# Chunk attention of one transformer stage: a round loop with per-head masks replaced by one unrolled program with masks for groups of four heads

## The diff under test

The rounds are replaced by one unrolled block, without barriers between tiles; its order is a list of slots on each engine. The norms of all tiles come first. Heads fall into four groups of four (head // 4 for the queries, head % 4 for keys and values). ScalarE writes four scaled and masked copies of the queries of four tiles, GpSimd one masked copy of the keys for each of four heads, and a tile's scores are 16 products of 128 columns in place of 4 of 512. The values are computed once for each 32 partitions and masked by VectorE. TensorE turns the probabilities in four transposes, and the context is 16 products of 32 columns that land turned and need no sum over heads. The scaling of the probabilities and the addition to X move to GpSimd. The chunk means are taken after all tiles. The attention over the means is changed in the same way, and the masks come from one new table.

```diff
+    GROUPS = TILES // GROUP
+    SCORE_BANKS, TURN_BANK, VALUE_BANK, CONTEXT_BANKS, GROUP_BANKS = (0, 1), 2, 3, (4, 5), (6, 7)
...
+        wl, wg = sb("wl", [P, 4, DIM]), sb("wg", [P, 4, DIM])
+        masks = sb("masks", [P, 4 + 4 + QUADS + DIM + 2 * DIM])
+        quad_mask, group_scale = masks[:, 0:4], masks[:, 4:8]
+        mean4, block_mask = masks[:, 8:8 + QUADS], masks[:, 12:12 + DIM]
+        pair_mask = masks[:, 12 + DIM:12 + 3 * DIM]
...
+        stats, mv = sb("stats", [P, TILES, 6]), sb("mv", [P, TILES, 2])
+        var, rstd, tmp = sb("var", [P, TILES]), sb("rstd", [P, TILES]), sb("tmp", [P, 2, TILES])
+        xl, chunk = sb("xl", [P, TILES, DIM]), sb("chunk", [P, TILES, DIM])
+        xlT, kT = sb("xlT", [P, 2, GROUP * P]), sb("kT", [P, 2, GROUP * P])
+        qexp = sb("qexp", [P, 2, 4, GROUP * P])
+        kexp, vblk = sb("kexp", [P, 2, QUADS, 4, CH]), sb("vblk", [P, 4, QUADS, DIM])
+        mx, den, rden = sb("mx", [P, H]), sb("den", [P, H]), sb("rden", [P, 2, H])
+        e, eT, ctxT = sb("e", [P, 2, H, CH]), sb("eT", [P, 2, 4, P]), sb("ctxT", [P, 2, P])
...
-        def round_of(t, new, score, mix):
...
+        SLOTS = range(-6, TILES + 2)
...
+                def turn_rows(g):
+                    pe.wait_ge(S["xl_ready"], g + 1)
+                    if g >= 2:
+                        pe.wait_ge(S["k_ready"], g - 1)
+                    for i in range(GROUP):
+                        mm = pe.transpose(ps[:, GROUP_BANKS[g % 2], P * i:P * i + P], xl[:, GROUP * g + i, :], ident)
+                    mm.then_inc(S["xT_ps"], 1)
+                def project_q(g):
+                    pe.wait_ge(S["xT_ready"], g + 1)
+                    pe.matmul(ps[:, GROUP_BANKS[g % 2], :], wl[:, 0, :], xlT[:, g % 2, :], start=True, stop=True)\
+                        .then_inc(S["q_ps"], 1)
+                def project_k(g):
+                    pe.wait_ge(S["q_ready"], g + 1)
+                    pe.matmul(ps[:, GROUP_BANKS[g % 2], :], wl[:, 1, :], xlT[:, g % 2, :], start=True, stop=True)\
+                        .then_inc(S["k_ps"], 1)
+                def project_values(t):
+                    g, i = t // GROUP, t % GROUP
+                    pe.wait_ge(S["xT_ready"], g + 1)
+                    if t:
+                        pe.wait_ge(S["vblk_ready"], t)
+                    for j in range(QUADS):
+                        first = P * i + CH * j
+                        for c in range(4):
+                            mm = pe.matmul(ps[CH * c:CH * c + CH, VALUE_BANK, DIM * j:DIM * j + DIM],
+                                           xlT[:, g % 2, first:first + CH], wl[:, 2, :], start=True, stop=True)
+                    mm.then_inc(S["v_ps"], 1)
+                def scores(t):
+                    g, i = t // GROUP, t % GROUP
+                    pe.wait_ge(S["q_ready"], g + 1)
+                    pe.wait_ge(S["kexp_ready"], t + 1)
+                    if t >= 2:
+                        pe.wait_ge(S["shifted"], t - 1)
+                    for quarter in range(4):
+                        for j in range(QUADS):
+                            first = P * i + CH * j
+                            mm = pe.matmul(ps[CH * j:CH * j + CH, SCORE_BANKS[t % 2], P * quarter:P * quarter + P],
+                                           qexp[:, g % 2, quarter, first:first + CH],
+                                           kexp[:, t % 2, j].rearrange("p h k -> p (h k)"), start=True, stop=True)
+                    mm.then_inc(S["scores_ps"], 1)
+                def turn_probs(t):
+                    pe.wait_ge(S["probs_ready"], t + 1)
+                    if t:
+                        pe.wait_ge(S["turned"], t)
+                    for c in range(4):
+                        mm = pe.transpose(ps[:, TURN_BANK, P * c:P * c + P],
+                                          e[:, t % 2, 4 * c:4 * c + 4, :].rearrange("p h k -> p (h k)"), ident)
+                    mm.then_inc(S["turned_ps"], 1)
+                def context(t):
+                    pe.wait_ge(S["turned"], t + 1)
+                    pe.wait_ge(S["vblk_ready"], t + 1)
+                    if t >= 2:
+                        pe.wait_ge(S["chunk_ready"], t - 1)
+                    for j in range(QUADS):
+                        own = slice(CH * j, CH * j + CH)
+                        for c in range(4):
+                            quarter = slice(CH * c, CH * c + CH)
+                            mm = pe.matmul(ps[quarter, CONTEXT_BANKS[t % 2], own], vblk[:, t % 4, j, quarter],
+                                           eT[:, t % 2, c, own], start=True, stop=True)
+                    mm.then_inc(S["ctx_ps"], 1)
+                def rows_out(t):
+                    pe.wait_ge(S["ctx_ready"], t + 1)
+                    pe.matmul(ps[:, CONTEXT_BANKS[t % 2], 256:256 + DIM], ctxT[:, t % 2, :], wl[:, 3, :],
+                              start=True, stop=True).then_inc(S["y_ps"], 1)
+                def sums(t):
+                    pe.wait_ge(S["chunk_ready"], t + 1)
+                    return pe.matmul(ps[:, GROUP_BANKS[0], QUADS * t:QUADS * t + QUADS], chunk[:, t, :], mean4,
+                                     start=True, stop=True)
+                pe.wait_ge(S["weights_loaded"], 5 * 16)
+                for n in SLOTS:
+                    if valid(n - 2):
+                        context(n - 2)
+                    if group_at(n + 6) is not None:
+                        turn_rows(group_at(n + 6))
+                    if group_at(n + 5) is not None:
+                        project_q(group_at(n + 5))
+                    if group_at(n + 4) is not None:
+                        project_k(group_at(n + 4))
+                    if valid(n - 2):
+                        rows_out(n - 2)
+                    if valid(n - 1):
+                        turn_probs(n - 1)
+                    if valid(n + 2):
+                        project_values(n + 2)
+                    if valid(n + 1):
+                        scores(n + 1)
...
+                for t in range(TILES):
+                    mm = sums(t)
+                mm.then_inc(G["sums_ps"], 1)
+                pe.wait_ge(S["spread_loaded"], 5 * 16)
+                pe.wait_ge(G["sums_ready"], 1)
+                pe.matmul(ps[:, 0, 0:NCH], wg[:, 0, :], sumT[:, 0, :], start=True, stop=True)
+                pe.matmul(ps[:, 1, 0:NCH], wg[:, 1, :], sumT[:, 0, :], start=True, stop=True)
+                pe.matmul(ps[:, 3, 0:DIM], sumT[:].rearrange("p r n -> p (r n)"), wg[:, 2, :], start=True, stop=True)
+                pe.transpose(ps[0:NCH, 2, 0:P], sumT[:, 0, :], ident).then_inc(G["proj_ps"], 1)
+                pe.wait_ge(G["gq_ready"], 1)
+                pe.wait_ge(G["gk_ready"], 1)
                 for b in range(2):
+                    for half in range(2):
+                        mm = pe.matmul(ps[64 * half:64 * half + 64, 4, 256 * b:256 * b + 256], gq[:, 2 * half + b, :],
+                                       gk[:].rearrange("p h k -> p (h k)"), start=True, stop=True)
+                mm.then_inc(G["gscores_ps"], 1)
+                pe.wait_ge(G["gprobs"], 1)
+                for c in range(4):
+                    mm = pe.transpose(ps[:, 5, P * c:P * c + P], ge[:, 2 * c:2 * c + 2, :].rearrange("p h k -> p (h k)"),
+                                      ident)
+                mm.then_inc(G["gturned_ps"], 1)
+                pe.wait_ge(G["gturned"], 1)
+                pe.wait_ge(G["gv_ready"], 1)
+                for pair in range(2):
+                    for quarter in range(4):
+                        half, b = quarter // 2, quarter % 2
+                        mm = pe.matmul(ps[32 * quarter:32 * quarter + 32, 6, 0:NCH],
+                                       gv[:, pair, 32 * quarter:32 * quarter + 32], geT[:, 2 * b + pair, half, :],
+                                       start=pair == 0, stop=pair == 1)
+                mm.then_inc(G["gctx_ps"], 1)
+                pe.wait_ge(G["gctx_ready"], 1)
+                pe.matmul(ps[0:NCH, 7, 0:DIM], gctxT[:], wg[:, 3, :], start=True, stop=True).then_inc(G["gout_ps"], 1)
+                pe.wait_ge(G["gout_ready"], 1)
+                for t in range(TILES):
+                    mm = pe.matmul(ps[:, t // 4, P * (t % 4):P * (t % 4) + DIM], spread[:, P * t:P * t + P], gout[:],
+                                   start=True, stop=True)
+                    if t % 4 == 3:
+                        mm.then_inc(G["spread_ps"], 1)
...
+                def spread_queries(g):
+                    act.wait_ge(S["q_ps"], g + 1)
+                    if g >= 2:
+                        act.wait_ge(S["scores_ps"], GROUP * (g - 1))
+                    for c in range(4):
+                        ins = act.activation(qexp[:, g % 2, c, :], ps[:, GROUP_BANKS[g % 2], :], ACT.Copy,
+                                             scale=group_scale[:, c:c + 1])
+                    ins.then_inc(S["q_ready"], 1)
...
+                def keep_context(t):
```

(178 more changed lines are left out.)

102 lines of the change are left out of this document (24 added, 78 removed).

## What the kernel has to compute

```python
# x = x + chunk_attention(layernorm(x)); 64 chunks of 32 tokens, 16 heads of 8 values
def _mha_residual(x, Wq, Wk, Wv, Wo, num_heads):
    q = (x @ Wq).reshape(*lead, S, num_heads, hd)
    k = (x @ Wk).reshape(*lead, S, num_heads, hd)
    v = (x @ Wv).reshape(*lead, S, num_heads, hd)
    scores = jnp.einsum('...qhe,...khe->...hqk', q, k) * scale
    attn = jax.nn.softmax(scores, axis=-1)
    ctx = jnp.einsum('...hqk,...khe->...qhe', attn, v)
    ctx = ctx.reshape(*lead, S, D)
    return x + ctx @ Wo
chunks = x.reshape(B, nC, CHUNK, D)
chunks = _mha_residual(chunks, Wq_l, Wk_l, Wv_l, Wo_l, NUM_HEADS)
summaries = chunks.mean(axis=2)
global_ctx = _mha_residual(summaries, Wq_g, Wk_g, Wv_g, Wo_g, NUM_HEADS)
enhanced = chunks + global_ctx[:, :, None, :]
```

## Baseline

| | before |
|---|---|
| measured, median of 3 runs | 4176.59 us (4173.04 to 4177.93) |
| the profiled execution's own time, its span | 4173.57 us, 4171.8 us |
| mean granted TensorE clock | 0.908 |
| busy share of the span: TensorE, VectorE, ScalarE, GpSimd | 84%, 66%, 43%, 37% |

### Profiler output for the unedited kernel

One profiled execution on the slowest core, in us unless ns is written; L12 is line 12 of the kernel. 1 busy time (PEld: TensorE's weight loads), 2 busy tenths in 40 slices (PEclk: granted clock), 3 DMA queues, 4 the chain that ended last, 5 costly groups with the idle time before them and its releaser, 6 DMA issues. The chain is left out here.

```text
span 4171.8 us, 59847 instructions
## 1 busy us (share of the span) xinstructions
PE 3505.7 (84%) x22189; PEld 2135.3 (51%) x22189; DVE 2748.3 (66%) x5121; ACT 1813.8 (43%) x3243; POOL 1525.3 (37%) x981
## 2 busy tenths in 40 slices
PE   6999999999634532379984999999999999988997
PEld 4787877877511221257772333333333333335776
DVE  4556565565458755577775677677767776757776
ACT  2343444443200001079981333333333333337997
POOL 1211212111000000056650655565565556656664
PEclk9999999999755555689996999999999999999999
DMA  2000000000010000000001000000000000010000
GB/s 86 1 1 1 1 1 1 1 1 1 5 43 0 0 6 0 8 34 2 2 2 35 1 1 1 1 1 1 1 1 1 1 1 1 1 41 1 2 2 12
DMA packets 22047, 31.16 MB, mean 7 GB/s; under 512 B 8866, under 2 KB 18508, under 8 KB 20300
## 3 DMA queue, kind: packets, MB, share of 16 engines
q1 hardware_dynamic: 21772, 27.46, 2.2%
HBM read 26.40 MB, written 1.05 MB: 7 GB/s over the span
## 5 line engine op out<-in xcount | busy, mean ns | idle before, releaser
L2763 POOL TENSOR_TENSOR global_acc_pool<-global_acc_pool,global_probs 128x1024 f32<-128x1024 f32 x320 | 776.3, 2426 | 470.8 <-ACT global_probs L2716 454.0
L2716 ACT ACTIVATE global_probs<-global_ps 128x1024 f32<-128x1024 f32 x512 | 524.7, 1025 | 884.0 <-PE global_ps L2589 823.0
L2811 DVE TENSOR_REDUCE global_part<-global_ps 128x2 f32<-128x1024 f32 x512 | 624.5, 1220 | 430.6 <-PE global_ps L2571 430.5
L2589 PE MATMUL global_ps<-global_q,global_k 64*128 64x512 f32 x2048 | 523.0, 589 | 0.0
L2600 PE MATMUL global_ps<-global_probs,global_v 128*64 128x512 f32 x2048 | 495.7, 605 | 0.0
L2571 PE MATMUL global_ps<-global_khh,global_qhh 64*128 64x512 f32 x1024 | 325.1, 632 | 35.7 <-DVE global_part L2811 33.7
L992 DVE COPY_PREDICATED delta_Y<-delta_tri,delta_ps 128x512 f32<-128x512 uint32 x192 | 140.2, 730 | 290.9 <-PE delta_ps L531 290.9
L2587 PE MATMUL global_ps<-global_mrow,global_first 64*128 64x512 f32 x1024 | 323.9, 629 | 0.0
L898 POOL TENSOR_TENSOR delta_gm<-C_tile,delta_g 128x1024 f32<-128x1024 f32 x16 | 30.3, 1896 | 715.8 <-PE delta_ps L451 685.7
L2600 PEld LDWEIGHTS global_ps<-global_probs,global_v 128*64 128x64 f32 x2048 | 124.3, 136 | 282.5 <-issue 161.4
L2571 PEld LDWEIGHTS global_ps<-global_khh,global_qhh 64*128 64x128 f32 x1024 | 98.0, 188 | 322.9 <-DVE global_part L2811 259.2
(11 more groups left out here) (595 smaller groups left out, 7094.8 us busy)
## 6 DMA issues: line engine op xcount, KB each, us to landing
delta_cw<-in_conv_taps SPq DMA_DIRECT2D x4, 1024.0 KB, 11.1
local_tab<-in_rot_tables SPq DMA_DIRECT2D x2, 2048.0 KB, 12.0
local_tab<-in_rot_tables SPq DMA_DIRECT2D x2, 1536.0 KB, 7.6
localw_wqkv<-in_L_ffn_wqkv SPq DMA_DIRECT2D x2, 768.0 KB
delta_wqkvz<-in_L_attn_a_W_qkvz SPq DMA_DIRECT2D x1, 1024.0 KB, 5.8
local_tab<-in_rot_tables SPq DMA_DIRECT2D x2, 512.0 KB, 4.1
global_cos<-in_rope_cos SPq DMA_DIRECT2D x2, 512.0 KB, 10.4
global_sin<-in_rope_sin SPq DMA_DIRECT2D x2, 512.0 KB, 11.9
```

The costliest lines, as they stand in the source:

```text
L2589: mm = pe.matmul(ps[:, 2 * (at % 2) + s, :], k2[own, group_of(u) % 2, P * k:P * k + P], q[own, u % 3, :], start=False, stop=True)
L2716: act.activation(probs[:, at % RING, :], ps[:, 2 * (at % 2):2 * (at % 2) + 2, :].rearrange("p b n -> p (b n)"), ACT.Exp).then_inc(S["probs ...
L2763: ins = eng.tensor_tensor(sums[:, u % 2, :], sums[:, u % 2, :], probs[:, at % RING, :], ALU.add)
L2811: dve.tensor_reduce(part[:, u % 2, r % SLOTS, :], ps[:, 5:7, :], X_AXIS, ALU.max)\
```

## Expected

TensorE was taken to bound the new tile; slots of 93 us, fill 21 and tail about 28 made a 142 us stage. With the likeliest cut put at 197 us, the forecast was 3980 us, range 3950 to 4025.

## Measured

| | before | after |
|---|---|---|
| measured median | 4176.68 us (4173.04 to 4177.93) | 3948.65 us (3940.43 to 3951.86) |
| profiled execution, its span | 4173.57 us, 4171.8 us | 3940.43 us, 3938.6 us |
| mean granted TensorE clock | 0.908 | 0.941 |
| the stage, first load to the next stage's first load | 353.9 us | 121.7 us |

The spans of the two profiled executions differ by 233.2 us and the stage alone lost 232.2 of them, so the rest of the kernel did not gain.

The account below looks back on a forecast made before the run.

Parts of the forecast that it names:

- VectorE bounds the old rounds: Old stage of 354 us: VectorE sets a closed round of 19.0 us, being busy for 231 of 300 us.
- The clock: TensorE's clock in the stage: granted 0.50 in the old rounds, expected to rise because TensorE then hardly pauses.
- the clock will lag: Reason for putting the stage's likeliest saving at 197 us, where the high clock gave 212 and the low one 165.
- the likeliest cut: Time expected to leave the stage: 197 us, between 212 us at the high clock and 165 at the low one.
- TensorE bounds the new tile: New tile: TensorE needs 8 us at the low clock, VectorE about 3.5, GpSimd at least 2.5, ScalarE about 2.4.
- The time of a tile: New stage: 8 us a tile at the low clock, 5.3 at the high one; about 17.5 slots are 93 us.
- Fill and tail: New stage's start and end: fill 21 us, tail about 28 us with the chunk means put in it.
- The way to the other side: Column groups of 128-column instructions do not run side by side: tile about 20 us, stage 373, kernel 4196; slower 0.03.

## Review

### Why the time fell by more than was forecast

The forecast was 3980 us with a range of 3950 to 4025; the kernel took 3948.65 us, down from 4176.68. Its steps:

**VectorE bounds the old rounds: right, and it is the main cause of the outcome.** The change takes masked copies for all 16 heads off VectorE (two products of 2048 elements per partition and a strided sum, 8.15 us of a 19.0 us round), and with them the norm chain, the scaling, the turning of the probabilities and an addition. With VectorE's three wide passes put back alone, into buffers that nothing reads, the stage grew from 121.7 to 240.7 us, and with all of that VectorE work put back to 313.0 us: 191.3 of the 232.2 us that the stage lost. Both runs kept the new program, its order and its missing barriers, and in both VectorE was nearly always busy (229.64 of 240 us in the second). A barrier put between all slots of the changed kernel cost 6.3 us. So less work on VectorE is the main source of the gain. The order, the missing barriers, TensorE's new products and the clock are not separated; with VectorE's old work in place they are worth 41 us together, 52 if the put-back products had taken their old 2.29 us. Of the 41 us, 28 lie between the first maximum and the last output addition (295 us in the kernel before, 267 with the work put back) and 13 behind it, where the attention over the chunk means was rewritten too. VectorE's wait for the projections, 2.58 us in each old round and 41 us in 16, can account for the first part, but that is argued from the trace only. The old rounds with less work on VectorE and nothing else changed were not run.

**The clock: it rose, as forecast, but the lag I allowed for was not there.** The step "the clock will lag", 15 us taken off the likeliest cut, fell. TensorE was busy for 7.62 of the 8 us from 1192 to 1200 while the first tiles were projected, and the granted clock was 0.50 up to 1196 and 1.00 from 1197 on, before VectorE's first maximum at 1199.96. The Trainium skill, in "TensorE: Matmul & The Clock Gate", Part 1, says that the engine is throttled by default and that sustained activity releases it; this trace agrees, with 0.50 at 1192, when TensorE began to work almost without a pause, and 1.00 at 1197. In the old rounds the clock was worth little. With idle TensorE time in them filled by unused products the clock was 0.94 in place of 0.50, VectorE's wait for the projections fell by 0.86 us a round (14 us in all), and the kernel took 4187.74 us, because the added products held back the end of the rounds. In the new tiles it is worth more. With the wide passes put back the clock fell, and in a tile at 0.50 it was 1.68 us from the first value product to the first score product, in place of 0.87 at 1.00; if both kinds of products took 0.8 us more, a tile of 4.17 us would take about 5.8, and 16 tiles about 26 us more (an estimate from these rows).

**TensorE bounds the new tile: wrong. A closed chain of waits does.** TensorE was busy for 15.79 of 20 us from 1200 to 1220. With the same instructions and only the scores put ahead of the values in TensorE's queue, a tile went from 4.17 to 3.50 us and the stage from 121.7 to 114.0. In the changed kernel the values wait for VectorE to empty their only bank of PSUM, the scores stand behind the values, and VectorE's next maximum waits for the scores.

**The time of a tile: the term that was mis-sized most.** I had 8 us at the low clock and an estimate of 5.3 at the high one, 93 us for 17.5 slots. The steps of 128 columns were priced well: 0.24 us at the low clock, and at the high one eight of them (all values) took 0.87 us. But halving 7.0 to 7.8 us of products gives 3.5 to 3.9, and I added 0.8 us of ScalarE's time in full and then more on top for no row; in the changed kernel TensorE waited 0.40 us for that step of ScalarE in a slot that had nothing else to do between, and not at all where a group's transposes lay there. Measured is 4.17 us a tile, and 70.3 us from the first maximum to the last tile's output addition (1199.96 to 1270.25). That is 23 us less than forecast; with the 15 us for the lag it makes 38.

**Fill and tail: right.** 21.9 us to the first maximum (forecast 21) and 29.5 us after the last addition (forecast 28). The sum of the errors, -23 - 15 + 2, is the 35 us by which the stage came out under the 157 us that the forecast stood on.

**The way to the other side, column groups that do not run side by side and 20 us a tile: it did not come about.** The 32 value products of a tile, which go to four sets of 32 output partitions in turn, took 0.87 us, four every 0.109 us. With neighbouring products sent to the same 32 partitions, they started 0.11 us apart, so one alone took as long as four side by side, as that step had it. But the end of one set's products still ran beside the start of the next set's: the values took 1.84 us, a tile 6.50 and the stage 157.9, still 196 us less than before. A kernel in which none run side by side was not run. The stage of 373 us that the step gave does not follow from its 20 us a tile either: by the same sum, 17.5 slots with 21 and 28 us around them, it is 399 us and the kernel 4222; 373 goes with 18.5 us a tile. The Trainium skill, in "TensorE: Matmul & The Clock Gate", Part 3 on packing small matmuls, states a measured gain of 2.38 for three column tiles of 512 columns; from four sets of 128 columns the gain here was 4 against products 0.11 us apart, and 2.1 (1.84 to 0.87 us) against the swapped order.

### What to carry to other kernels

Where one engine is busy for four fifths of a loop, price a rewrite by the work that leaves that engine, and only then by order, barriers and clock. For the new loop, add up each engine's work, but then walk the waits once round: a single buffer with its reader behind other work in one queue and its writer ahead of other work in the next closes a chain longer than any engine's sum, and swapping two calls may open it (here 0.67 us of 4.17). When a clock may double, halve the products and nothing else, and put no margin on a term that no row asks for.

### What was not expected of the hardware

GpSimd slowed down when it ran beside added VectorE products that had both operands in SBUF. The groups of GpSimd, first with the change alone, then with the wide passes put back (mean ns of one after the bar):

```profile
L1551 POOL TENSOR_TENSOR chunks_kexp<-chunks_kT,chunks_masks 128x128 f32<-128x128 f32 x64 | 23.6, 401 | 134.0 <-ACT chunks_kT L1491 131.0 <-PE chunks_ps L1375 2.3
```

```profile
L1542 POOL TENSOR_TENSOR chunks_e<-chunks_e,chunks_rden 128x512 f32<-128x512 f32 x16 | 47.5, 2966 | 14.0 <-DVE chunks_rden L1619 14.0
L1552 POOL TENSOR_TENSOR chunks_kexp<-chunks_kT,chunks_masks 128x128 f32<-128x128 f32 x56 | 47.2, 871 | 1.9 <-PE chunks_ps L1376 1.9
L1558 POOL TENSOR_TENSOR X<-chunks_chunk,X 128x128 f32<-128x128 f32 x16 | 7.3, 456 | 77.2 <-DVE chunks_chunk L1611 77.2
```

In one tile of the second run:

```profile
1280.40 0.46 POOL L1558 TENSOR_TENSOR X<-chunks_chunk,X 128x128 f32<-128x128 f32 x1 [4.62 <-DVE chunks_chunk L1611]
...
1281.12 5.28 DVE L1590 TENSOR_TENSOR chunks_wide<-chunks_xl,chunks_mx 128x2048 f32<-128x2048 f32 x2
1281.28 2.97 POOL L1542 TENSOR_TENSOR chunks_e<-chunks_e,chunks_rden 128x512 f32<-128x512 f32 x1 [0.42 <-DVE chunks_rden L1619]
```

The scaling of the probabilities went from 1050 to 2966 ns, the key copies from 401 to 871 ns. VectorE's own products took 2.64 us, against 2.29 with one operand in PSUM and GpSimd idle, in the kernel before; how much of that is the operands' place and how much GpSimd was not run apart. The Trainium skill, in "SBUF — State Buffer", "Who interferes with whom", names the port pair that the two engines share as the only one that causes contention, and an exclusive lock. That instructions of both engines grow longer where they overlap agrees with it, and so does GpSimd's addition to X, which runs before VectorE's products begin (1280.40) and kept its time (459 ns with the change alone, 456 here). That one engine stands still for a whole instruction of the other is not what these rows show: GpSimd's product began inside VectorE's first one and ended at 1284.25, some 0.5 us after it (1281.12 + 2.64), and alone it takes 1.05 us. In the changed kernel VectorE's wide operands mostly come from PSUM, and GpSimd's product stood at 1050 ns.
